# Attention of eight small images: score products on four row groups, and a softmax with the keys on partitions

## The edit

Attention goes by halves of four images instead of by images.

- The scores are made twice. `query_scores` makes them with queries on the partitions, in banks 0 to 3, one bank for each image: four masks, then the four products of 128 columns, then the four of 256. The four images lie on four different groups of 32 partitions. `key_scores` makes them again with keys on the partitions, in banks 4 to 7 (half 0) or 2 to 5 (half 1), with the mask turned as well.
- Maxima: two DVE reductions for each half, over four banks at a time (`row_maxima`), write the negated maxima into columns 0, 32, 64 and 96 of a zeroed tile `nmax`. Two transposes on PE turn them into rows (`maxima_turned`), ACT copies these into `nmt`, and `less_maxima` adds them to the key-side scores by products that contract over a single partition.
- Exponentials: ACT takes them straight into `probt`, two images at a time (`probabilities(bh, i)`, 768 columns), with no bias and no sums. The pieces need no turning.
- Sums: `attend(bh, i)` multiplies two images' exponentials by a block of ones, then by the values; ACT makes the inverse of the sums as exp(-ln) (`inverse_sums`), and DVE multiplies in `residual`, which has one instruction more.
- Banks move; `value_copy` goes from DVE to ACT; the seven `keep_warm` products behind attention are gone. POOL has two more tiles to fill at the start (`ones` is now 128 x 128, `nmax` 128 x 512) and two more instructions for the identity in bf16.

```diff
-        nmax = sb("nmax", [P, B, 2])
-        prob = mmat[:, :, :, :].rearrange("p g q t -> p (g q t)")[:, 0:B * 384].rearrange("p (b t) -> p b t", b=B)
+        nmax = sb("nmax", [P, BH, NC, P])
+        nmt = sb("nmt", [P, BH, L])
...
+        ST_BANK = [4, 2]
+        PAIRS = [(2, 3), (0, 1)]
...
+            def value_copy(bh):
+                act.wait_ge(S["v_done"], bh + 1)
+                act.activation(val[:, NC * bh:NC * bh + NC, :, :].rearrange("p k q c -> p (k q c)"),
+                               bank[6 + bh][:, L:2 * L], ACT.Copy).then_inc(S["v_copied"], 1)
+            def maxima_copy(bh):
+                act.wait_ge(S["nmt_done"], bh + 1)
+                act.activation(nmt[:, bh, :].rearrange("p (k t) -> p k t", k=NC), banks[:, 0:2, 384:512], ACT.Copy)\
+                   .then_inc(S["nmt_copied"], 1)
+            def probabilities(bh, i):
+                q0, at = PAIRS[i][0], ST_BANK[bh] + PAIRS[i][0]
+                act.wait_ge(S["st_done"], 2 * bh + i + 1)
+                act.activation(probt[:, BQ * bh + q0:BQ * bh + q0 + 2, :], banks[:, at:at + 2, 0:384], ACT.Exp)\
                    .then_inc(S["prob_ready"], 1)
+            def inverse_sums(bh):
+                act.wait_ge(S["den_done"], bh + 1)
+                act.activation(lden[:, bh, :], bank[(7, 1)[bh]][:, 0:L], ACT.Ln).then_inc(S["lden_ready"], 1)
+                act.wait_ge(S["lden_ready"], bh + 1)
+                act.activation(rden[:, bh, :], lden[:, bh, :], ACT.Exp, scale=-1.0).then_inc(S["rden_ready"], 1)
...
+            def query_scores(bh):
+                pe.wait_ge(S["bf_ready"], 4)
+                pe.wait_ge(S["gate_ready"], 2)
+                if bh == 1:
+                    pe.wait_ge(S["nmt_copied"], 1)
+                for q in range(BQ):
+                    pe.matmul(bank[q][:, 0:384], idb[:, 0:Q], caus[:, :], start=True, stop=False)
                 pe.wait_ge(S["q_ready"], bh + 1)
+                pe.wait_ge(S["h1_ready"], bh + 1)
+                for q in range(BQ):
+                    r = slice(C * q, C * q + C)
+                    pe.matmul(bank[q][:, 0:Q], qt[r, bh, 0:Q], h1[r, bh, 0:Q], start=False, stop=False)
+                for q in range(BQ):
+                    r = slice(C * q, C * q + C)
+                    mm = pe.matmul(bank[q][:, Q:3 * Q], qt[r, bh, Q:L], h1[r, bh, :], start=False, stop=True)
+                mm.then_inc(S["s_done"], 1)
+            def maxima_turned(bh):
+                pe.wait_ge(S["nmax_ready"], 2 * (bh + 1))
+                for k in range(NC):
+                    mm = pe.transpose(bank[k][:, 384:512], nmax[:, bh, k, :], packs["ident"])
+                mm.then_inc(S["nmt_done"], 1)
+            def key_scores(bh):
+                if bh == 0:
+                    pe.wait_ge(S["q_ready"], 2)
+                    pe.wait_ge(S["v_copied"], 2)
                 else:
+                    pe.wait_ge(S["nmax_ready"], 4)
+                    pe.wait_ge(S["prob_ready"], 2)
+                for q in range(BQ):
+                    pe.matmul(bank[ST_BANK[bh] + q][:, 0:384], caus[:, 0:Q], idb[:, :], start=True, stop=False)
...
+            def less_maxima(bh, i):
+                pe.wait_ge(S["nmt_copied"], bh + 1)
+                for q in PAIRS[i]:
+                    r = slice(C * q, C * q + 1)
+                    pe.matmul(bank[ST_BANK[bh] + q][:, 0:L], ones[r, :], nmt[r, bh, :], start=False, stop=False)
...
+            def attend(bh, i):
+                pe.wait_ge(S["prob_ready"], 2 * bh + i + 1)
                 pe.wait_ge(S["v_copied"], bh + 1)
+                den_bank, o_bank = ((bank[7], bank[6]), (bank[1], bank[0]))[bh]
+                for q in PAIRS[i]:
+                    pe.matmul(den_bank[C * q:C * q + C, 0:L], ones[:, 0:C], probt[:, BQ * bh + q, 0:L], start=True, stop=False)
...
+            query_scores(0)
             values(0)
...
+            key_scores(0)
+            maxima_turned(0)
+            less_maxima(0, 0)
+            less_maxima(0, 1)
+            query_scores(1)
+            attend(0, 0)
+            attend(0, 1)
+            maxima_turned(1)
+            key_scores(1)
+            less_maxima(1, 0)
+            less_maxima(1, 1)
             centre2(0)
+            attend(1, 0)
             variance2(0)
+            attend(1, 1)
             route_bias(0)
+            route(0)
             centre2(1)
-            keep_warm(2, 7)
             variance2(1)
...
+            def row_maxima(bh):
...
+                dve.tensor_reduce(nmax[:, bh, 0, 0::C], banks[:, 0:BQ, 0:Q], AX_X, ALU.max, negate=True)\
                    .then_inc(S["nmax_ready"], 1)
...
             def residual(bh):
-                dve.wait_ge(S["o_att_done"], BQ * (bh + 1))
-                dve.tensor_tensor(t2[:, bh, :], bank[1 + bh][:, 0:L], x1[:, bh, :], ALU.add).then_inc(S["t2_ready"], 1)
+                dve.wait_ge(S["o_att_done"], bh + 1)
+                dve.wait_ge(S["rden_ready"], bh + 1)
+                dve.tensor_tensor(onorm[:, bh, :], bank[(6, 0)[bh]][:, 0:L], rden[:, bh, :], ALU.mult)\
+                   .then_inc(S["onorm_ready"], 1)
+                dve.wait_ge(S["onorm_ready"], bh + 1)
+                dve.tensor_tensor(t2[:, bh, :], onorm[:, bh, :], x1[:, bh, :], ALU.add).then_inc(S["t2_ready"], 1)
...
+            row_maxima(0)
+            row_maxima(1)
             residual(0)
             ln2_centred(0)
             ln2_scale(0)
+            residual(1)
             find_top1(0)
```

More of the change, by code:

```diff
@@ L134, in program @@
         eps = sb("eps", [P, 1])
-        ones = sb("ones", [1, P])
+        ones = sb("ones", [P, P])
         bn_st = sb("bn_st", [P, BH, 6])
@@ L189, in program @@
         fin = sb("fin", [P, N])
-        bank = [ctx.enter_context(nc.psum_tensor(f"bank{i}", [P, 512], F32)) for i in range(8)]
+        banks = ctx.enter_context(nc.psum_tensor("banks", [P, 8, 512], F32))
+        bank = [banks[:, i, :] for i in range(8)]
         names = (
@@ L481, in store_copy @@
                 act.wait_ge(S["mixed"], k + 1)
-                act.activation(fin[:, k * Q:(k + 1) * Q], bank[k % 2 * 7][:, 0:Q], ACT.Copy)\
+                act.activation(fin[:, k * Q:(k + 1) * Q], mixed_bank[k][:, 0:Q], ACT.Copy)\
                    .then_inc(S["fin_ready"], 1)
[L485 to L489, removed]
+            value_copy(0)
+            value_copy(1)
+            maxima_copy(0)
+            probabilities(0, 0)
+            probabilities(0, 1)
+            inverse_sums(0)
+            maxima_copy(1)
+            probabilities(1, 0)
             ln2_square(0)
-            turned(6)
-            turned(7)
+            probabilities(1, 1)
             ln2_root(0)
+            inverse_sums(1)
             ln2_square(1)
@@ new lines, in less_maxima @@
+            def less_maxima(bh, i):
[4 more added lines that the diff above has]
+                for q in PAIRS[i]:
+                    r = slice(C * q, C * q + 1)
+                    mm = pe.matmul(bank[ST_BANK[bh] + q][:, L:3 * Q], ones[r, :], nmt[r, bh, Q:L], start=False, stop=True)
+                mm.then_inc(S["st_done"], 1)
@@ L842, in experts @@
                 if j == 0:
[L843 removed]
+                    pe.wait_ge(S["prob_ready"], 4)
                 if j >= 4:
@@ L1192, in _ @@
             over = lambda t, bh: spread(t[:, bh, :], [P, NC * BQ, E])
-            logits = [bank[1 + bh][:, 0:NC * BQ * E].rearrange("p (k e) -> p k e", e=E) for bh in range(BH)]
+            logits = [cen2_bank[bh][:, 0:NC * BQ * E].rearrange("p (k e) -> p k e", e=E) for bh in range(BH)]
             def find_top1(bh):
@@ L1282, in weighted @@
                                   ALU.mult).then_inc(S["mix_ready"], 1)
-            value_copy(0)
-            row_max(0)
-            value_copy(1)
-            for b in range(1, B - 1):
-                row_max(b)
-                normalise(b - 1)
-            row_max(7)
+            row_maxima(0)
+            row_maxima(1)
             residual(0)
-            normalise(6)
-            normalise(7)
-            residual(1)
             ln2_centred(0)
             ln2_scale(0)
+            residual(1)
             find_top1(0)
```

157 lines of the change are left out of this document (56 added, 101 removed).

## The computation

```python
Q = embeddings @ W_Q                    # embeddings: layer-normed, (8, 256, 32)
K = embeddings @ W_K
V = embeddings @ W_V
scores = jnp.einsum('bqd,bkd->bqk', Q, K) / jnp.sqrt(32.0)
causal = jnp.tril(jnp.ones((256, 256), dtype=bool))
masked = jnp.where(causal[None, :, :], scores, -jnp.inf)
probs = jax.nn.softmax(masked, axis=-1)
out = jnp.einsum('bqk,bkd->bqd', probs, V)   # then out + residual, layer norm, experts
```

## Where the time went without the edit

| | |
|---|---|
| median of 3 runs | 119.74 us (118.44 to 121.64) |
| the profiled execution, first to last instruction, its own time | 120.4 us |
| PE busy | 107.4 us (89%), 520 matrix products |
| PEld busy | 61.5 us (51%) |
| DVE busy | 69.5 us (58%) |
| ACT busy | 45.4 us (38%) |
| POOL busy | 18.5 us (15%) |
| granted clock of PE, mean | 0.855 |

### Profiler output for the unedited kernel

How to read it: one execution, slowest core, us unless ns; L and a number is a source line. 1 busy time by engine, 2 the same in 40 slices (tenths; PEclk the granted TensorE clock), 3 DMA queues, 4 the chain that set the end, 5 groups by cost and what they waited for, 6 DMA issues and landing times.

```text
span 120.4 us, 1556 instructions
## 1 busy us (share of the span) xinstructions
PE 107.4 (89%) x520; PEld 61.5 (51%) x522; DVE 69.5 (58%) x191; ACT 45.4 (38%) x115; POOL 18.5 (15%) x25
## 2 busy tenths in 40 slices
PE   6999999489979499599679789999999999999892
PEld 2467664153436245137427545635435556658691
DVE  0369879884793872914252367742142516999950
ACT  4040886950470330003446735650441552200200
POOL 8893000089200000000000000000000000008000
PEclk9999999999999999955876999555555599968998
DMA  4960000000000000000000000000000000000001
GB/s 84 379 263 0 0 0 0 0 0 8 0 0 0 0 0 5 0 0 0 0 0 3 0 0 0 0 5 0 0 0 0 0 0 0 8 0 0 29 14 44
DMA packets 1303, 2.54 MB, mean 21 GB/s; under 512 B 144, under 2 KB 784, under 8 KB 1296
## 3 DMA queue, kind: packets, MB, share of 16 engines
q1 hardware_dynamic: 1152, 2.31, 5.3%
q10 hardware_dynamic: 144, 0.14, 0.6%
HBM read 2.19 MB, written 0.26 MB: 20 GB/s over the span
## 4 chain that ended last, share of the span: by engine, by line
PE 75%; DVE 14%; ACT 5%; issue 3%; DVEq 0%
PE bank L512 7%; PE bank L664 6%; DVE lmat L1023 5%; PE bank L795 5%; PE bank L667 5%; PE bank L847 5%; PE bank L786 5%; PE bank L804 4%; PE bank L620 4%; PE bank L785 4%; PE bank L877 4%; PE bank L530 3%; PE bank L674 3%; PE bank L784 2%; PE bank L723 2%
## 5 line engine op out<-in xcount | busy, mean ns | idle before, releaser
L302 POOL TENSOR_TENSOR lmat<-lmat 128x512 f32<-128x512 f32 x2 | 2.5, 1294 | 77.5 <-DVE lmat L1279 77.5
L1023 DVE TENSOR_TENSOR_SCAN lmat<-bank,data 128x512 f32<-128x512 f32 x8 | 9.6, 1216 | 3.7 <-PE bank L602 3.7
L512 PE MATMUL bank<-warm 128*128 128x512 bf16 x28 | 10.2, 506 | 1.2 <-DVE warm L927 1.2
L664 PE MATMUL bank<-mmat,dtbx 128*32 128x128 f32 x64 | 8.9, 310 | 2.4 <-DVE mmat L1029 2.0
L620 PE MATMUL bank<-cbd,s 128*128 128x512 f32 x16 | 8.4, 609 | 1.7 <-DVE cbd L1014 1.5
L1163 DVE TENSOR_REDUCE nmax<-bank 128x1 f32<-128x128 f32 x8 | 2.3, 292 | 11.8 <-PE bank L786 11.8
L459 ACT ACTIVATE cbd<-bank 128x384 f32<-128x384 f32 x8 | 3.8, 490 | 12.9 <-PE bank L795 12.9
L664 PEld LDWEIGHTS bank<-mmat,dtbx 128*32 128x32 f32 x64 | 3.0, 113 | 9.2 <-issue 6.1
L786 PE MATMUL bank<-h,qt 32*128 32x256 f32 x16 | 7.0, 533 | 0.0
L667 PE MATMUL bank<-cpfx,hst 16*32 16x128 f32 x32 | 6.9, 297 | 0.0
L795 PE MATMUL bank<-pa,mmat 128*128 128x128 f32 x24 | 6.3, 400 | 0.0
(11 more groups left out here) (188 smaller groups left out, 215.4 us busy)
## 6 DMA issues: line engine op xcount, KB each, us to landing
pc<-in_pc SPq DMA_DIRECT2D x1, 962.5 KB, 7.0
pb<-in_pb SPq DMA_DIRECT2D x1, 446.0 KB, 4.6
pd<-in_pd SPq DMA_DIRECT2D x1, 336.0 KB, 7.4
x<-in_x SPq DMA_DIRECT2D x1, 256.0 KB, 3.9
out<-fin SPq DMA_DIRECT2D x4, 64.0 KB, 1.6
pa<-in_pa ACTq DMA_DIRECT2D x1, 133.5 KB, 4.0
```

The costliest lines, as they stand in the source:

```text
L512: pe.matmul(bank[scratch][:, :], warm[:, 0:P], warm[:, :], start=True, stop=True)
L664: mm = pe.matmul(y, dtbx[:, d, k, q, :], m if d == 0 else back(m), start=True, stop=(step == 0))
L1023: dve.tensor_tensor_scan(lmat[:, i, :], dab_bank[i % 2][:, :], data1[:, d, :], 0.0, ALU.mult, ALU.add).then_inc(S["scanned"], 1)
```

## Expected

The prediction took PE, at clock 0.50 for two thirds of attention, as the bound. 12.2 won in attention less 0.5 for pairs and 1.5 for the tail gave 10.2: 120.4 to 110.2, less 0.7, 109.5 us; range 106.3 to 115.5.

## Measured

The changed kernel took 113.28 us (median of 4 runs, 111.83 to 115.28) beside 119.09 (117.97 to 121.64) for the kernel before: a ratio of 0.951. The changed kernel is 5.8 us faster, where 10.2 were forecast; the forecast time was 109.5, and its range of 106.3 to 115.5 holds the measured one. Executions of one kernel differ here by how long the clock of PE stands at 0.50: the four of the changed kernel took 111.83, 112.51, 114.04 and 115.28 us at a mean granted clock of 0.938, 0.904, 0.909 and 0.877, and the profiled one is the last of them. A run's time lies 1.8 us above its span.

What follows compares the result with a forecast made beforehand.

Steps and rivals of the forecast that it cites:

- the rival with half of attention at 0.50: Attention: the clock falls again for half of the phases on the path, giving 113.5 us; chance 0.15.
- The chain through attention: From `h1` of half 0 to routing: steps summed at clock 1.00 end at 88.15 instead of 101.00, 12.2 left.
- Four row groups as free as two: Score phases: products of four images run side by side at one image's cost, 0.84 us at clock 1.00.
- One behind the other: Rival, attention: four row groups do not overlap, so phases cost 19.4 us more, 129 in all; chance 0.05.
- One-row products: Subtraction of maxima: products over one partition priced as over 32, 0.84 us for a half, between 0.4 and 1.68.
- the 0.5 taken off for pairs one behind the other: Attention: 0.5 us off the gain, as second pairs stand behind first pairs in the list; possible 0 to 1.5.
- Products in the order of the list: Rival, PE: no product starts before those ahead of it; 7.9 us more, 117.4, no change; chance 0.05.
- The clock in attention: Attention: PE's clock at 1.00 in most of it, where before it stood at 0.50 for two thirds.
- the tail's term: Behind attention: without the seven zeros the first blocks of `mixed` run at half clock, costing 1.5 us.
- The sign that the prediction named for a right tail: Tail: `mixed` would show records of 0.21 us in its first block.
- cover: Tail: before, DVE's second routing ends about when the first two blocks of `mixed` do, so could hide their slowness.
- tail as before: Rival, tail: no loss there and all pairs side by side, 2.0 us less, 107.5; chance 0.10.

Runs made afterwards that it cites:

- e3: The changed kernel with score products issued image by image, each with its mask on all rows ahead; 140.03 us.
- e4: The kernel before the change, with two products of zeros behind each image's scores in attention; 114.65 us, ratio 0.958.
- e1: The changed kernel with the seven products of zeros back at their old places behind attention; 107.42 us.
- e1b: The changed kernel with the seven products of zeros back, run once more without any edit; 111.79 us.
- c2: The changed kernel run again without any edit, beside later runs; 115.3 us.
- e8: The changed kernel with only the last four of the seven products of zeros back, ahead of the turn of the weights; 111.62 us.
- e2b: The changed kernel with the second routing moved behind the first four experts, no products of zeros; 116.34 us.
- e2: The changed kernel with the second routing moved behind the first four experts and 17 products of zeros; 109.18 us.
- e6: The changed kernel with the seven zeros back, two layer-norm instructions later on DVE, and PE instead of POOL summing blocks 0 and 1; 110.39 us.

## Looking back

### Why the prediction was right, and where it was off

The forecast of attention was right in its mechanism and nearly in its size; the time lies inside the range partly by luck. The tail cost 7.3 instead of 1.5 in the profiled execution, more than the range allowed for it, and the 1.6 won there ahead of attention, which no term held, gave some of that back. The measured 113.28 also lies next to 113.5, the rival with half of attention at 0.50, which did not happen.

**The chain through attention: right, step by step.** Forecast and measured, counted from the end of `h1` of half 0: key-score masks 2.6 and 2.74 (the added wait for the value copies is there, 0.56 idle); first exponential 5.96 and 6.23; first exponential of half 1 12.1 and 12.53; routing 17.86 and 18.10. The exponential was put at 0.90 and took 0.82; DVE's maxima at 1.8 and took 1.83 (69.78 to 71.61). The 0.15 that the sum adds where a wait ends a phase stands in no row of before; DVE's maxima started 0.05 behind the end of the query scores (69.73). Two slips in the working move nothing: by its own terms the masks and key scores of half 1 end at 81.5, not 81.4; and the 0.7 between the profiled 120.4 and the median sets a span against a time, which lies 1.8 higher, but 119.74 less 10.2 is 109.5 all the same.

**Four row groups as free as two: right.** The phase cost 0.88, where one image costs 0.84. One behind the other (129 us) is what e3 shows when the masks stand between, and not otherwise. The Trainium skill ("TensorE: Matmul & The Clock Gate", Part 3, "Measured speedup vs the span model") gives 3.07 for four row tiles of 512 columns. By it, as an estimate, the four products of 256 columns would take 4 x 0.43 / 3.07 = 0.56; the trace does not agree, with 0.43.

**One-row products: near the middle that I took.** I priced 0.84 for a half, 0.99 with the wait, and both ends 0.4 and 1.68; all four images took 0.73 + 0.22 = 0.95, both pairs together. Of the 0.5 taken off for pairs one behind the other, attention as a whole used 0.24 (18.10 against 17.86).

**Products in the order of the list: fell.** In order of time PE's records of half 0 read

```profile
77.08 0.39 PE L860 MATMUL banks<-cbd,val 128*32 128x256 f32 x2
77.09 0.41 PE L853 MATMUL banks<-cbd,ones 128*32 128x256 f32 x2
...
77.51 0.28 PE L863 MATMUL banks<-cbd,val 128*32 128x128 f32 x2
```

where the sums of the second pair (L853) stand behind the values of the first (L860 and L863) in the list and start before L863.

**The clock in attention: right that it rises; this was most of the gain.** The forecast put all of attention at 1.00 and it was. I argued it from masks, sums and values on all rows and scores on four groups at once. Half of that argument falls: in e3 a mask on all rows stands in every image and the clock went down all the same. The other half stands: of two kernels that differ only in the order of these products, and so in whether the images overlap, the one that overlaps them kept the clock. e4 kept it in another way, with zeros on all rows in each image. What the chip goes by was not found, only that idle time alone is not it: PE was busy for 10.00 of 10.00 at 0.50 and for 9.96 at 1.00 in e4, and in the kernel before it was busy without a gap from 72.0 to the fall at 75.4. The Trainium skill ("TensorE: Matmul & The Clock Gate", "Why this matters for your kernels") names idle gaps between bursts of products as what to avoid against a drop in the middle of a kernel; this trace shows a drop without such a gap.

**The step that failed: the tail's term.** "I take 1.5, nearest to one block", with the clock back "in the course of `mixed`", and 5 to 6 as the price if it never came back. In the profiled execution it came back only at 109.4, and the tail lost 7.3: the copy of `cen2` 0.81 late on DVE, which I had as 0.65; the second routing 0.76 late behind experts at 0.50; so `mixed` starts 2.45 later behind the routing (11.53 against 9.08); blocks 0 and 1 cost 2.55 more together, the products of block 2 2.24 more, and the last block nothing. The sign that the prediction named for a right tail, records of 0.21 in the first block of `mixed`, did not come: they took 0.36 (0.72 for two). I counted the cost of the clock from `mixed` on, and let the experts ahead of it, at 0.50 from 88.9 to 98.3, cost nothing "as before"; before, the clock stood at 0.50 there for 3.4 us only (106.1 to 109.5). The "cover" named there, DVE's second routing, is itself fed by PE (`route(1)`), so it moved with it. e1 is the test: the same kernel with the seven zeros has a tail of 18.54 and takes 107.42 us, which is the rival "tail as before" (107.5); its repetition e1b took 111.79. Four of the products of zeros cost 1.39 before, and the clock fell while they ran (106.1); all seven brought back 3.5 (e1b beside c2) to 5.9 us (e1 against the first result).

**What stays open.** The clock in the tail differs between executions with and without zeros (e1b, e8), and only profiled executions show where it fell. What holds it, beyond the zeros being there, was not found: the order of the experts does not (e2b), and more zeros with that order made the time steadier (e2) but no shorter. The zeros of e1 fill waits of PE: from 86.0 to 88.9 us it was busy for 2.05 us in the changed kernel, where the clock then fell, and for 2.81 in e1, where it held. But in e8 it was busy for 2.94 of the 3.10 us from 88.0 to 91.1, and the clock fell. e1 and e2 have no interval against before, only their runs. e1's tail is still 1.2 us longer than before's, 1.05 of it by DVE's two waits for the layer norm of half 1; e6 freed DVE and lost the gain on PE, so no version's median beat e1's. And the kernel before, when its clock holds, comes close to the changed one (111.7 us): how much of the change is left with the clock held in both, only the estimate under e4 says.

### What to carry to other kernels

Price a change that makes PE's products denser in one stage also in the next: what PE does there at half clock shows up as waits on the engines that it feeds. Products of zeros that look like dead weight can help to hold the clock of the stretch behind them; before dropping them, read the granted clock of that stretch, not their own place on the chain. Keep products on different row groups next to each other in the list: with a product on all rows between them the overlap was gone here, and the clock with it.

### What was not expected of the hardware

- The clock stood at 0.50 with PE busy nearly or all the time: 9.44 of 10.00 us in e3, 10.00 of 10.00 in the changed kernel's tail; in the kernel before it fell at 75.4, with PE busy without a gap since 72.0. In attention it was held by inserting more products (e4: 0.54 us of zeros in each image of 2.75), which cost less than they saved.
- With a mask on all rows between them (e3), the images' products ran one behind the other at either level: an image took 0.41 + 0.43 + 0.27 = 1.11 us at 1.00 and 0.43 + 1.15 + 0.43 = 2.01 at 0.50, where the grouped phase takes 0.88 for all four, and its four masks 0.65.
- Two tiny instructions on DVE took 0.95 and 1.18 us beside POOL's additions and 0.17 and 0.23 without them (e1, e6), while a reduction during POOL's first addition (at 95.36) took 0.22; the one instruction between the two took 0.21. POOL added from 95.28 to 97.83 in e1, in two pieces, and each of the two instructions starts in one of these. The Trainium skill ("SBUF — State Buffer", "Who interferes with whom") says that a DVE instruction with two inputs in SBUF contends with a GpSimd instruction that reads SBUF, and that a reduction never does; these runs agree.
